# Every second residual add of the post-norm moved from VectorE to GpSimd, in a two-layer sandwich block

## The edit

The add of an odd tile is recorded for GpSimd instead of VectorE, on a stream named `ga`; that of an even tile stays on VectorE. Operands, buffers and the order of recording are the same.

```diff
@@ -321,10 +321,12 @@ def post_ln(src_tiles):
-                b.op("v", "tensor_add", X.t[:, tt * 1024: tt * 1024 + D],
+                eng, kw = ("g", {"stream": "ga"}) if tt % 2 else ("v", {})
+                b.op(eng, "tensor_add", X.t[:, tt * 1024: tt * 1024 + D],
                      X.t[:, tt * 1024: tt * 1024 + D],
                      XT.t[:, xs * 1024: xs * 1024 + D],
-                     r=XT.res[xs:xs + 1] + X.res[tt:tt + 1], w=X.res[tt:tt + 1])
+                     r=XT.res[xs:xs + 1] + X.res[tt:tt + 1], w=X.res[tt:tt + 1],
+                     **kw)
```

## What the kernel has to compute

```python
def _layernorm(x, axis=-1, eps=1e-5):
    m = jnp.mean(x, axis=axis, keepdims=True)
    v = jnp.var(x, axis=axis, keepdims=True)
    return (x - m) / jnp.sqrt(v + eps)
...
x = x + _layernorm(_L0_attn_ref(_layernorm(x), Wq, Wk, Wv, Wo))
x = x + _layernorm(_L0_ffn_ref(_layernorm(x), W_r, W_k, W_v, mu_r, mu_k))
x = x + _layernorm(_L1_attn_ref(_layernorm(x), W_attn, W_k2, W_proj))
x = x + _layernorm(_L1_ffn_ref(_layernorm(x), weights, scale, bias))
```

## The kernel as it stood

| | before |
|---|---|
| time, median of 2 runs | 8086.09 us (8035.45 and 8136.73) |
| profiled execution, its own time | 8046.37 us |
| its span on the slowest core | 8044.7 us |
| span of the 8 cores | 7976.1 to 8044.7 us |
| TensorE matmul busy | 5205.7 us (65%) |
| VectorE busy | 2751.1 us (34%) |
| ScalarE busy | 2816.3 us (35%) |
| GpSimd busy | 376.6 us (5%), nearly all DMA issues |
| chain that ended last | PE 50%, VectorE 15%, ScalarE 14%, DMA 11%, issue 9% |

### Profiler output for the unedited kernel

How to read it: one execution, slowest core, us unless ns; L and a number is a source line. 1 busy time by engine, 2 the same in 40 slices (tenths; PEclk the granted TensorE clock), 3 DMA queues, 4 the chain that set the end, 5 groups by cost and what they waited for, 6 DMA issues and landing times.

```text
span 8044.7 us, 86487 instructions; the slowest of 8 cores (7976.1 to 8044.7 us)
## 1 busy us (share of the span) xinstructions
PE 5205.7 (65%) x27152; PEld 2893.9 (36%) x27392; DVE 2751.1 (34%) x4225; ACT 2816.3 (35%) x3259; POOL 376.6 (5%) x580
## 2 busy tenths in 40 slices
PE   4777776486566666655457777765875666666554
PEld 2444554232233333332134445442332333333322
DVE  3333332413333333333433333324133333333344
ACT  3443444312333333333144344433014333333341
POOL 0000000000000000000100000000000000000000
PEclk8777777798666666656667777776876666666676
DMA  3222222112122221111222232221121222221112
GB/s 38 18 18 26 19 18 17 14 15 20 7 14 12 11 11 11 7 10 11 54 34 18 20 24 18 19 19 13 13 20 5 12 11 12 13 14 7 10 11 50
DMA packets 244287, 139.97 MB, mean 17 GB/s; under 512 B 210946, under 2 KB 211074, under 8 KB 243842
## 3 DMA queue, kind: packets, MB, share of 16 engines
q1 hardware_dynamic: 21634, 33.72, 12.1%
q0 software_dynamic: 222208, 100.70, 9.4%
HBM read 117.59 MB, written 16.78 MB: 17 GB/s over the span
## 4 chain that ended last, share of the span: by engine, by line
PE 50%; DVE 15%; ACT 14%; DMA 11%; issue 9%; DVEq 0%; ACTq 0%; POOL 0%; POOLq 0%; SPq 0%
PE ps L114 26%; PE psa L114 13%; PE psb L114 11%; DMA TF<-TF 9%; ACT BCb L114 9%; DVE TF L114 6%; ACT XT L114 4%; DVE TBF L114 2%; DVE CH L114 2%; DVE XN L114 1%; DVE QST L114 1%; DVE BCb L114 1%; DVE ODD L114 1%; DVE WP L114 1%; DMA KST<-CH 1%
## 5 line engine op out<-in xcount | busy, mean ns | idle before, releaser
L114 ACT ACTIVATE BCb<-psa 128x1024 bf16<-128x1024 f32 (+1 forms) x1088 | 1059.2, 973 | 2216.9 <-PE psb L114 2068.2
L114 PE MATMUL ps<-BCb,VST 128*65 128x256 bf16 x6400 | 1247.6, 377 | 346.6 <-DVE BCb L114 324.5
L114 PEld LDWEIGHTS ps<-BCb,VST 128*65 128x65 bf16 x6400 | 991.9, 159 | 598.4 <-issue 430.5
L114 DVE RECIPROCAL TF<-ps 1x512 f32<-1x512 f32 x256 | 858.0, 3352 | 883.6 <-PE ps L114 480.5
L114 ACT ACTIVATE BCb<-psb 128x1024 bf16<-128x1024 f32 (+1 forms) x1088 | 1054.7, 969 | 67.8 <-PE psb L114 58.2
L114 PE MATMUL ps<-XN,WP 128*128 128x512 bf16 x2936 | 815.8, 436 | 61.0 <-DVE CH L114 19.2
L114 PE MATMUL ps<-IDENTB,BA 128*128 128x128 bf16 x1024 | 129.4, 306 | 636.4 <-ACT BA L114 514.8
L114 PE MATMUL psa<-QST,KST 65*128 65x256 bf16 x2048 | 373.8, 314 | 241.1 <-ACT BCb L114 191.8
L114 PEld LDWEIGHTS ps<-XN,WP 128*128 128x128 bf16 x3072 | 335.7, 111 | 499.2 <-issue 272.0
L114 PE MATMUL psa<-XN,WP 128*128 128x512 bf16 (+1 forms) x1250 | 427.8, 426 | 125.4 <-DVE WP L114 107.5
L114 PE MATMUL psb<-QST,KST 65*128 65x256 bf16 x2048 | 385.4, 322 | 107.8 <-ACT BCb L114 89.5
(11 more groups left out here) (118 smaller groups left out, 5410.4 us busy)
## 6 DMA issues: line engine op xcount, KB each, us to landing
TF<-TF SPq DMA_DIRECT2D x256, 128.0 KB, 6.2
out<-X POOLq DMA_DIRECT2D x32, 512.0 KB, 4.9
X<-x POOLq DMA_DIRECT2D x32, 256.0 KB, 13.7
WP<-Wk POOLq DMA_DIRECT2D x32, 256.0 KB, 4.9
QST<-CH POOLq DMA_DIRECT2D x32, 256.0 KB, 2.9
KST<-CH POOLq DMA_DIRECT2D x32, 256.0 KB, 2.9
WP<-Wattn POOLq DMA_DIRECT2D x32, 256.0 KB, 4.6
WP<-Wq POOLq DMA_DIRECT2D x16, 256.0 KB, 4.6
```

The lines of the kernel that those rows point to most:

```text
L114: instr = getattr(obj, rec["f"])(*rec["a"], **rec["k"])
```

## A guess before measuring

ScalarE was taken to bound the post-norm; 0 us gained, 113 us for eight post-norms and 8 us twice for stores summed to about 129 us. From the profiled 8046 us and timed runs up to 8137, it expected 8185 us, range 8110 to 8300.

## On the chip

New time over old: 1.0161, so slower.

The changed kernel takes 8171.11 us (median of 11 runs) against 8066.09 us (10 runs of the kernel before). It is slower, with a ratio of 1.0161 and a 95% interval of 1.0112 to 1.021; whether it reaches 2% the interval leaves open. In some executions the cores of one die show a lower granted clock (about 0.70 against 0.72) and take about a per cent longer, and the ratio leaves out the longest of these, which the two medians contain.

A forecast was written before the change was run, and what follows sets the result against it.

The forecast's parts named there:

- Nothing gained on VectorE: Post-norm: removing 64 adds of 0.69 us from VectorE, which idles 0.44 us a tile, gains 0 us.
- The round: Post-norm, slot 1: activation, hops and GpSimd add (likeliest 2.45 us) take 3.91 us, 1.65 more; with statistics' wait, 113 us.
- The stores: End of each sequence: 15 store issues of 0.53 us come behind GpSimd's last add, 8 us, twice.
- Sharing between VectorE and GpSimd: Post-norm: if sharing stretches GpSimd's add to 3.5 us, the sum is some 195 us and the time passes 2%.

## Afterwards

### Why the prediction was right

**The main cause.** The change cost core 7 about 125 us, and its traces account for 128: the eight post-norms, in which ScalarE now waits for GpSimd's slower add, became 95.6 us longer in sum, and the stores of the output, which now come behind all the adds in GpSimd's queue, cost 32.6 us. In the post-norm ScalarE writes normalized tiles in turn into two slots of a buffer, and a slot can be written again only when the add of its last tile has read it. Before, a pair of tiles took ScalarE 2.26 us and VectorE's adds of 0.69 us fitted behind it. With the odd add on GpSimd, ScalarE waits at the odd slot for an add of 2.12 us: activation 1.24, add 2.12, hops of about 0.3, together 3.65 us a round. Seven rounds cost 7 x 1.39 = 9.7 us more. The next norm's statistics on ScalarE then wait 2.6 us for the last add, because all GpSimd adds raise one common counter (the stream) and whoever depends on one of them waits for its whole count. ScalarE's time from the start of the post-norm to these statistics went from 18.1 to 30.5 us, and 12.3 is just that sum. With GpSimd's add cut to a quarter of its columns (0.67 us) the sixteen activations ran in one block of 18.21 us again; with half (1.15 us) the time to the statistics was 22.3 to 22.7 us, while VectorE's adds took 0.69 us as before. With three slots for the odd tiles, waits on single adds and stores between the adds together, the wait for GpSimd was gone while its adds kept 2.12 us.

**Nothing gained on VectorE: right.** The prediction gave 0 us for taking 64 adds from an engine that idled 0.44 us for each tile. With GpSimd's waits taken away the time to the statistics was still 21.2 to 22.0 us and not under 18.1.

**The round: right in mechanism, a little too dear.** The prediction took 2.45 us for GpSimd's add, as two reads at an activation's pace; it took 2.12, so the loss per post-norm was about 12.2 us and not 14. The Trainium skill, "GPSIMD Engine Reference", section 3.1, has 4497 ns for a 2048-element f32 add; half of it gave the prediction an estimate of 2.25 us, and the trace's 2.12 us is 6% less and decides.

**The stores: right in direction, too cheap by half.** The prediction had 8 us for each sequence end, by counting issues of 0.53 us. The issues did take 8.53 us for 16, but the stores then had to land. Before, most of them landed while later adds ran, and the next loads waited 7.32 us behind the last issue; after, they waited 17.23 us. From the last add to the first load it took 25.7 us against 8.4 before, 17.3 more. The step that was missing was the landing of 16 transfers of 512 KB. With the stores put between the adds the wait for landing fell to 5.67 us; with GpSimd's adds cut to a quarter, so that only the late stores were left, the sequence end was still 16.2 us longer than before the change.

**The two misses cancel, and that is luck.** The prediction was 113 us for eight post-norms and 16 us for two ends, 129 in sum. Core 7 shows 95.6 and 32.6, in sum 128.2 us: one term 17 us too high, the other 17 us too low. The measured median, 8171 us, lies close to the predicted 8185, although the medians differ by 105 us only: the prediction started from 8046 us, one profiled time, and the kernel before has a median of 8066.

**Sharing between VectorE and GpSimd: the other way round.** The prediction feared that sharing could stretch GpSimd's add to 3.5 us. In the change GpSimd's adds stayed at 2.11 to 2.12 us and VectorE's grew from 0.69 to 1.6. That did not count in the change, as VectorE was done before its slot was needed. Once the wait for GpSimd was taken away, VectorE's longer add became the next wait of ScalarE: 21.2 to 22.0 us to the statistics instead of 18.1.

**Why a single repair gave little.** Three odd slots alone left 28.1 to 30.5 us to the statistics, because a wait on the stream's count reaches the newest add whatever slot it read; waits on single adds alone left 27.5 to 27.9 us, because the one odd slot remains. Either is enough to hold ScalarE, so neither repair alone releases it.

### What to carry to other kernels

Moving work away from an engine that waits gave nothing back here, and it costs as soon as the slower operation plus its hops is longer than the pace of the producer over the slots between them: compare that round with the pace (here 3.65 with 2.26 us) before the move. Look also at what else stands in the new engine's queue, and count the landing of transfers that get pushed behind the last operation. When a repair gives nothing, read which instruction released the wait before the theory is dropped: a wait on a common semaphore count can hold the engine just as the buffer did.

### What the runs showed of the hardware that had not been expected

GpSimd's bf16 add of two tiles in SBUF took 0.666, 1.149 and 2.115 us for 256, 512 and 1024 columns: a line of 0.18 us and 1.89 ns a column fits all three. VectorE's add of 1024 columns took 0.69 us.

Adds of the two engines held each other up. In the changed kernel VectorE's add began at 1517.34 inside a GpSimd add that ended at 1518.43, and ended at 1518.97, 0.54 us after it; with three odd slots, waits on single adds and moved stores together it ended 0.55 us after it too. Where VectorE's waiting add came through between two GpSimd adds, the second of these took 2.44 instead of 2.12 us. VectorE and GpSimd of core 7, with three odd slots alone, the second odd tile of a post-norm:

```profile
1514.37 1.64 DVE L114 TENSOR_TENSOR X<-X,XT 128x1024 bf16<-128x1024 bf16 x1 [1.57 <-ACT XT L114]
1515.55 2.44 POOL L114 TENSOR_TENSOR X<-X,QST 128x1024 bf16<-128x1024 bf16 x1
```

VectorE's statistics, with one input, took their 1.44 us for two beside a GpSimd add as without one. By the Trainium skill, "SBUF — State Buffer", "Who interferes with whom", a VectorE instruction with two SBUF inputs contends with a GpSimd instruction that reads SBUF, for ports held by an exclusive lock, where the order of issue decides who blocks; one with a single SBUF input outside the two-port modes does not contend. The trace agrees, with the numbers just given.
